# 32x32 block transposes on DVE, V expanded on chip and a new instruction order in an embedding, attention and feed-forward kernel

## The chip, the cores and the metric

The kernel runs on one core of a Trainium2 chip. The metric is the device time of one execution in microseconds (us), the lower the better. The core has a matrix engine (PE, with its weight loads shown apart as PEld), a vector engine (DVE), a scalar engine (ACT), a general engine (POOL) and a synchronisation engine (SP), each of which works through its own queue of instructions in order; semaphores tie the queues together. Data moves between DRAM and on-chip memory by DMA, which SP, ACT and POOL issue.

## The reference

One transformer layer on 4096 tokens (16 positions of 256 sequences) of width 256. Attention has 16 heads of 16, over the 16 positions of one sequence; LayerNorm has no learned parts.

```python
h = take(W, x, axis=1) moved to the last axis + b
a = layernorm(h)
q, k, v = per head from a @ in_proj_weight.T + in_proj_bias
attn = softmax(q @ k.T * 0.25)
h = h + (attn @ v) @ out_proj_weight.T + out_proj_bias
z = layernorm(h)
h = h + gelu(z @ ternary(W1).T + b1) @ ternary(W2).T + b2
```

`ternary(w)` is -1, 0 or 1: the weight over the mean of its magnitudes, rounded and clipped.

## The kernel before, in words

**Tiling.** The tokens are cut into 16 chunks of 256 (`NC`, `CT`), each two tiles of 128 rows (`T`). The loop over stages `s` carries out the attention of chunk `s`, the projections of chunk `s+1`, the second LayerNorm of chunk `s-1` and the first LayerNorm of chunk `s+2` or so. The feed-forward part works on blocks of two chunks (512 tokens): from stage 3 on, odd stages hold the first product of a block (`up`, eight steps `f` of four matmuls of 512 columns, then Gelu) and even stages the second (`down`). The last block stands after the loop. So the steady rhythm is a pair of stages, one up and one down. Projections use f16 high and low parts of activations and weights (three products for one), scores and contexts are in f32.

**Attention of a chunk.** PE writes the scores of all heads for groups of 32 queries and 32 keys (two sequences, the cross terms masked) into two PSUM banks; DVE takes the maxima (`softmax_top`, L416) and subtracts them (L420); ACT takes exponentials (`exponentials`, L674); PE turns the probabilities with eight f32 transposes of 128x128 through PSUM (`turn_probs`, L863); ACT copies them to SBUF (`turned_probs`, L711); PE multiplies them with `v_x` (`contexts`); DVE divides by the sums, which come from columns of a constant (`scale_context`, L426 and L432); PE turns the contexts (`turn_context`, L888); ACT and DVE split them into a high and a low f16 part (`high_context` L717, `low_context` L442); PE multiplies with the output weights (`attn_out`) and DVE adds the result to `hid` (`residual`, L384).

**V.** `v_x` holds V in a block-diagonal form, one block per head of a group of four, zero elsewhere. ACT empties V from PSUM (`values`, L704), SP writes it to DRAM (`values_out`, L235) and reads it back into the blocks with four DMAs (`values_in`, L246).

**LayerNorms and transposes.** DVE takes statistics (L349, L390), POOL the power -0.5 (L292 to L304), DVE normalises (L365, L404), ACT makes the high parts (L662, L668), DVE the low parts (L378, L410), and SP turns both by DMA transposes (`n1_turned` L217, `n2_turned` L228). Chunks 0 and 1 are turned by PE (L964) instead, with high and low parts made by ACT (L732) and DVE (L372).

**Feed-forward.** `gelu` on ACT (L726) reads a bank of PSUM and writes one of four `act` buffers; DVE makes the f16 high part (L529, a cast) and the low part (L531, a subtraction) in `parts`; `down_pair` multiplies them; DVE adds to `hid` in `finish` (L540, at the end L549). Ups use banks 6 and 7 by turns, downs the same two. DVE makes the ternary weights in stages 1 and 2 (`ternary`, L450 and L453) after sums of magnitudes (L503).

**Order.** It is written out by hand: the queue of each engine is a loop over `s` with calls of these helpers, with the waits inside them. PE's matmuls are all issued from the helper at L789, so its rows are told apart by their tiles. In PE's queue for a feed-forward stage the part after the turned probabilities reads:

```python
                elif n is not None:
                    down_pair(n, 0, 0)
                    contexts(s)
                    down_pair(n, 0, 1)
                    turn_context(s)
                    down_pair(n, 1, 0)
                    down_pair(n, 1, 1)
                    attn_out(s)
```

POOL gathers the rows of the table into `hid` (`gather`, L284) and adds the two biases by accumulating DMAs (L311, L316).

Of the kernel before, what the change touches and what calls it, by code (L numbers as in the profile page):

```python
# [29 lines left out]
VW = (HQ + 1) * HD  # L30
# [17 lines left out]
BANK_K, BANK_Q, BANK_V = 2, 3, 5  # L48
BANK_CT = BANK_ON = 4
BANK_FF = 6  # L50
ACT_BUFS = 4


def build(nc, idx, table, rows, cols, wq, wk, wv, wo, w1, w2, ident, mask_l, mask_r, v_dram, out):
    with ExitStack() as ctx:
# [3 lines left out]
        def sem(name):  # L59
# [28 lines left out]
        part_sum = sb("part_sum", [P, 2, 16])  # L88
# [16 lines left out]
        n1_t = sb("n1_t", [P, 2, 2 * KT, CT], F16)  # L105
# [4 lines left out]
        v_x = sb("v_x", [P, 2, T * G, HQ + 1, NH // HQ, HD])  # L110
# [4 lines left out]
        row_inv = sb("row_inv", [P, HALVES, NBLK, HQ])  # L115
        ctx_n = sb("ctx_n", [P, T, E])
        ctx_hi = sb("ctx_hi", [P, KT, CT], F16)
        ctx_lo = sb("ctx_lo", [P, KT, CT], F16)
        act = sb("act", [P, ACT_BUFS, BT * P])
# [7 lines left out]
        ps_ctx = ps[:, 0:HALVES, 0:NBLK * VW].rearrange("p r (j x) -> p r j x", j=NBLK)  # L127
# [8 lines left out]
        n1_landed = [sem(f"n1_landed{i}") for i in range(2)]  # L136
        vx_landed = [sem(f"vx_landed{i}") for i in range(2)]
        y_stored = [sem(f"y_stored{i}") for i in range(2)]
        n2_landed, vw_landed = sem("n2_landed"), sem("vw_landed")
# [7 lines left out]
        (abs_part, abs_ready, abs_total, limit_ready, below_ready, tern_ready) = (  # L147
            sem(n) for n in ("abs_part", "abs_ready", "abs_total", "limit_ready", "below_ready", "tern_ready"))
# [7 lines left out]
        (k_done, q_done, v_done, kx_ready, qs_ready, vs_ready) = (  # L156
            sem(n) for n in ("k_done", "q_done", "v_done", "kx_ready", "qs_ready", "vs_ready"))
        (scores_done, max_done, shift_done, exp_done, pt_done, pts_ready, ctx_done, inv_done, ctxn_ready, ct_done,
         ctxhi_ready, ctxlo_ready, attn_done, h1_ready) = (
            sem(n) for n in ("scores_done", "max_done", "shift_done", "exp_done", "pt_done", "pts_ready", "ctx_done",  # L160
                             "inv_done", "ctxn_ready", "ct_done", "ctxhi_ready", "ctxlo_ready", "attn_done",
                             "h1_ready"))
        (up_done, gelu_done, hi_done, lo_done, down_done, y_ready) = (
            sem(n) for n in ("up_done", "gelu_done", "hi_done", "lo_done", "down_done", "y_ready"))
# [7 lines left out]
        def chunk(c):  # L172
            return slice(c * T * E, (c + 1) * T * E)

# [11 lines left out]
        def after_feed_forward(s):  # L186

            return up_block(s - 1) is not None or down_block(s - 1) is not None
# [6 lines left out]
        def _(sp):  # L195
# [10 lines left out]
            sp.wait_ge(gathered[0], 16 * T)  # L206
            sp.dma_start(w12[:, 0, :], w1).then_inc(wff_landed[0], 16)
# [4 lines left out]
            def n1_turned(c):  # L212

                sp.wait_ge(n1lo_ready, c - 1)
                sp.wait_ge(v_done, c - 1)
                for t in range(T):
                    sp.dma_start_transpose(n1_t[:, c % 2, :, t * P:(t + 1) * P],  # L217
                                           n1_parts[:, c % 2, t].rearrange("p l e -> p (l e)"))\
                        .then_inc(n1_landed[c % 2], 16)
# [11 lines left out]
            def values_out(c):  # L231
                sp.wait_ge(vs_ready, c + 1)
                if c >= 2:
                    sp.wait_ge(vx_landed[c % 2], 64 * (c // 2))
                sp.dma_start(v_dram[c % 2].rearrange("(t p) e -> p t e", p=P), v_sb[:, c % 2]).then_inc(vw_landed, 16)  # L235

            def values_in(c):

                sp.wait_ge(vw_landed, 16 * (c + 1))
# [4 lines left out]
                by_class = v_dram[c % 2].rearrange("(g k) (a x) -> a k g x", k=32, a=HQ)  # L244
                for a in range(HQ):
                    sp.dma_start(v_x[32 * a:32 * a + 32, c % 2, :, a].rearrange("p g b d -> p g (b d)"), by_class[a])\  # L246
                        .then_inc(vx_landed[c % 2], 16)
# [7 lines left out]
            for s in range(-1, NC):  # L255
# [3 lines left out]
                if s >= 0 and live(s + 2):  # L259
                    n1_turned(s + 2)  # L260
                if live(s + 1):
                    values_out(s + 1)
# [4 lines left out]
                if live(s + 1):  # L267
                    values_in(s + 1)
# [11 lines left out]
        def _(pool):  # L280
# [43 lines left out]
            deviation1(0)  # L324
            deviation1(1)
            gather(2)
            add_output_bias(0)
            deviation1(2)
            gather(3)
            add_output_bias(1)  # L330
            gather(4)
            for s in range(NC + 1):
                if live(s - 1):
                    deviation2(s - 1)
                if live(s + 2):
                    add_output_bias(s + 2)
                if live(s - 1):
                    add_down_bias(s - 1)
                if live(s + 3):
                    deviation1(s + 3)  # L340
                if live(s + 5):
                    gather(s + 5)

        @block.vector
        def _(dve):
# [12 lines left out]
            def normalise1(c):  # L358
# [3 lines left out]
                if c >= 3:  # L362
                    dve.wait_ge(n1hi_ready, c - 2)
# [17 lines left out]
            def residual(c):  # L381
                dve.wait_ge(bo_added[c % 4], 16 * (c // 4 + 1))
                dve.wait_ge(attn_done, c + 1)
                nc.vector.scalar_tensor_tensor(hid[:, chunk(c)], ps[:, BANK_ON, :], o_down[:], hid[:, chunk(c)],  # L384
# [38 lines left out]

            def scale_context(c):
# [661 lines left out]
```

## Time and profile before

| | us |
|---|---|
| median of 3 runs | 360.23 (358.88 to 360.61) |
| the profiled execution's own time | 358.08 |
| its span, first to last instruction | 356.3 |
| PE busy | 298.0 (84%) |
| PE weight loads busy | 222.5 (62%) |
| DVE busy | 255.5 (72%) |
| ACT busy | 204.9 (57%) |
| POOL busy | 123.1 (35%) |

Times in rows are in microseconds from the span's start, unless marked ns. A group of instructions is told by its line, engine, operation, output and inputs with their shapes (partitions x elements), the count, busy time and mean duration. What stands after an arrow is what ended the idle time before an instruction. The granted clock of PE is a share of its full speed of 2.4 GHz.

### The profile page before, as it was taken

To read this page: it belongs to the slowest core of one execution; us is meant where nothing else is said; L and a number is where in the kernel's file an instruction comes from. 1 tells how busy PE (TensorE), PEld (TensorE's weight loads), DVE (VectorE), ACT (ScalarE), POOL (GpSimd) and SP (SyncE) were. 2 spreads that over 40 slices of the span, in tenths; PEclk is the share of its full clock that TensorE was granted. 3 is DMA by queue.
4 is the path that set the end of the run, shared out by engine and by line. 5 is a ranking of instruction groups with operands and counts; after the bars stand their busy time and mean duration, and the time that the engine had idled before them with its cause. 6 is when DMAs were issued, how large, how long until landed. Compare 5 with 4: busy or idle time off the path is not lost.

```text
span 356.3 us, 9773 instructions
## 1 busy us (share of the span) xinstructions
PE 298.0 (84%) x4000; PEld 222.5 (62%) x4000; DVE 255.5 (72%) x532; ACT 204.9 (57%) x345; POOL 123.1 (35%) x133
## 2 busy tenths in 40 slices
PE   8634739595989999889988998899889989598996
PEld 8523638474747774778567856785578558464645
DVE  7645545888889588867887688768776776639382
ACT  1117532745597549763986398548864886354060
POOL 3536740726352626171707180614040302021100
PEclk9958857878999999999999999999999999969899
DMA  7843990849392949295938886668257573521401
GB/s 264 222 161 59 198 158 2 149 91 195 62 196 35 180 120 192 37 175 125 178 62 160 138 140 71 121 149 131 49 109 130 101 80 63 118 31 29 90 29 60
DMA packets 72076, 41.51 MB, mean 117 GB/s; under 512 B 52448, under 2 KB 64992, under 8 KB 71776
## 3 DMA queue, kind: packets, MB, share of 16 engines
q1 hardware_dynamic: 61952, 27.43, 35.1%
q0 software_dynamic: 9216, 12.59, 25.7%
q10 hardware_dynamic: 864, 0.88, 0.7%
q8 instruction: 31, 0.51, 0.7%
q14 instruction: 13, 0.11, 0.1%
HBM read 20.43 MB, written 8.39 MB: 81 GB/s over the span
## 4 chain that ended last, share of the span: by engine, by line
PE 48%; DVE 18%; ACT 16%; issue 10%; DMA 6%; POOL 1%; SPq 1%; ACTq 0%; DVEq 0%; POOLq 0%
PE ps L789 43%; ACT k_x L695 7%; ACT act L726 3%; DVE w L529 3%; DMA hid<-in_table,idx_sb 3%; DVE shifted L420 2%; DVE row_max L416 2%; PE ps L863 2%; PE ps L888 2%; DVE w L531 2%; DVE stats L349 2%; ACT prob_t L711 1%; POOL hid L284 1%; DMA v_x<-v_dram 1%; ACT n_parts L662 1%
## 5 line engine op out<-in xcount | busy, mean ns | idle before, releaser
L789 PE MATMUL ps<-t,w 128*128 128x256 bf16 x512 | 63.5, 278 | 9.5 <-DVE w L531 9.3
L789 PE MATMUL ps<-n_t,t 128*128 128x512 f16 x256 | 62.8, 385 | 6.8 <-ACT act L726 6.4
L300 POOL TENSOR_SCALAR var<-mom 128x2 f32<-128x2 f32 x16 | 8.8, 551 | 163.4 <-DVE mom L396 163.4
L789 PEld LDWEIGHTS ps<-t,w 128*128 128x128 f16 x512 | 49.0, 99 | 21.0 <-DVE w L531 13.7
L695 ACT ACTIVATE k_x<-ps,cols_sb,k_down 128x256 f32<-128x256 f32 x128 | 61.7, 578 | 0.0
L284 POOL DMA_INDIRECT hid<-in_table,idx_sb x32 | 54.3, 1697 | 12.8 <-issue 7.6
L726 ACT ACTIVATE act<-ps,cols_sb 128x512 f32<-128x512 f32 x64 | 42.5, 703 | 16.0 <-PE ps L789 15.5
L531 DVE TENSOR_TENSOR w<-act,w 128x512 f16<-128x512 f32 x64 | 44.3, 692 | 2.2
L789 PE MATMUL ps<-n_t,w_hi 128*128 128x256 f16 x256 | 40.4, 283 | 6.3 <-DVE n_t L372 6.3
L789 PEld LDWEIGHTS ps<-n_t,t 128*128 128x128 bf16 x256 | 22.6, 98 | 36.8 <-ACT act L726 14.7
L681 ACT ACTIVATE q_t<-ps,cols_sb,w_down 128x256 f32<-128x256 f32 x32 | 16.3, 560 | 34.1 <-PE ps L789 34.1
L789 PEld LDWEIGHTS ps<-n_t,w_hi 128*128 128x128 f16 x256 | 24.9, 101 | 12.7 <-DVE n_t L372 6.7
L529 DVE CAST w<-act 128x512 f16<-128x512 f32 x64 | 27.4, 428 | 7.1 <-ACT act L726 7.1
L674 ACT ACTIVATE prob<-shifted 128x1024 f32<-128x1024 f32 x16 | 16.9, 1058 | 26.9 <-DVE shifted L420 25.8
L416 DVE TENSOR_REDUCE row_max<-ps 128x32 f32<-128x1024 f32 x16 | 19.6, 1223 | 12.5 <-PE ps L789 12.5
L789 PE MATMUL ps<-v_x,prob_t 128*32 128x80 f32 x1024 | 23.0, 247 | 5.3 <-DMA v_x<-v_dram 2.7
L789 PEld LDWEIGHTS ps<-v_x,prob_t 128*32 128x32 f32 x1024 | 20.1, 118 | 10.9 <-issue 8.0
L789 PE MATMUL ps<-n_t,w_lo 128*128 128x256 f16 x128 | 25.0, 278 | 0.0
L711 ACT ACTIVATE prob_t<-ps 128x1024 f32<-128x1024 f32 x16 | 16.4, 1022 | 12.3 <-PE ps L863 12.3
L863 PE MATMUL ps<-id_sb,prob 128*128 128x128 f32 x128 | 17.6, 283 | 4.5 <-ACT prob L674 4.5
L789 PE MATMUL ps<-k_x,q_t 64*32 64x128 f32 x1024 | 21.3, 308 | 0.0
L316 POOL DMA_DIRECT2D hid<-in_rows x16 | 14.4, 898 | 17.1 <-DVE n L404 16.2
(88 smaller groups left out, 504.4 us busy)
## 6 DMA issues: line engine op xcount, KB each, us to landing
hid<-in_rows SPq DMA_DIRECT2D x16, 256.0 KB, 5.2
hid<-bo_all POOLq DMA_DIRECT2D x16, 256.0 KB, 4.1
v_dram<-v_sb SPq DMA_DIRECT2D x16, 256.0 KB, 4.3
v_x<-v_dram SPq DMA_DIRECT2D x64, 64.0 KB, 3.3
hid<-in_rows POOLq DMA_DIRECT2D x16, 256.0 KB, 5.4
out<-y SPq DMA_DIRECT2D x14, 256.0 KB, 3.2
w<-in_w SPq DMA_DIRECT2D x2, 1024.0 KB, 7.9
n_t<-n_parts SPq DMA_TRANSPOSE x60, 4.5
```

Source lines behind the costliest of these rows:

```text
L284: nc.gpsimd.indirect_dma_start(hid[:, tile(c, t)], None, table, bass.IndirectOffsetOnAxis(ap=idx_sb[:, c * T + t:c * T + t + 1], axis=0), ...
L316: nc.gpsimd.dma_start(hid[:, chunk(c)], rows[:, ROW_B2, :], accum_op=ALU.add)\
L416: nc.vector.tensor_reduce(row_max[:], by_head, X, ALU.max).then_inc(max_done, 1)
L529: nc.vector.tensor_copy(act_hi[:, f, :], act[:, slot, :]).then_inc(hi_done, 1)
L531: nc.vector.tensor_tensor(act_lo[:, f, :], act[:, slot, :], act_hi[:, f, :], ALU.subtract)\
L674: nc.scalar.activation(prob[:], shifted[:], ACT.Exp, scale=SCALE).then_inc(exp_done, 1)
L681: last = nc.scalar.activation(q_t[:, c % 2, g, :], ps[:, BANK_Q, g * CT:(g + 1) * CT], ACT.Identity, bias=cols_sb[:, COL_BQ + g:COL_BQ + g ...
L695: last = nc.scalar.activation(k_x[:, c % 2, g, h, :], ps[:, BANK_K, g * CT:(g + 1) * CT], ACT.Identity, bias=cols_sb[:, col:col + 1], scal ...
L711: nc.scalar.activation(prob_t[:], ps_scores, ACT.Copy).then_inc(pts_ready, 1)
L726: nc.scalar.activation(act[:, (n - 1) % ACT_BUFS, :], ps[:, bank, :], ACT.Gelu, bias=cols_sb[:, COL_B1 + f:COL_B1 + f + 1]).then_inc(gelu_ ...
L789: return nc.tensor.matmul(o, l, r, start=start, stop=stop)
L863: last = nc.tensor.transpose(ps[:, r, j * BW:(j + 1) * BW], prob[:, r, j * BW:(j + 1) * BW], id_sb[:])
```

## The change

- Probabilities are turned by one DVE instruction per chunk, `nc.vector.transpose`, which turns each 32x32 block of a 128x1024 tile by itself; the transposes of PE and the copy of ACT go. Rows are then (group of 32 tokens, key), so contexts are computed by head: the output of head `h` of a group of four lands at partitions 32h, and `v_x` is block-diagonal over groups of 32 tokens, with the head as innermost index.
- The contexts are divided in one DVE instruction and turned by a second DVE transpose (128x512) to `ctx_t` in SBUF, which ACT and DVE then split. The output weights are permuted on the host to match.
- `v_x` is filled from `v_sb` by four DMAs from SBUF to SBUF (`values_placed`); the DRAM buffer goes. ACT zeroes `v_x` at the start.
- Ups use banks 4 to 7, and so do downs, one bank for 128 tokens, in halves of four `f` (`down_half`). Queries, values and the output projection share bank 3 from chunk 3 on.
- `act` has eight buffers; for `f` from 4 on ACT makes the high part (`high_part`), for `f` below 4 DVE still does.
- Sums of magnitudes go from DVE to ACT (`Abs` with an accumulated output); a half of the first `k_x` copies goes from ACT to DVE (`first_keys`).
- `n1_t` has three buffers, and n1 is normalised and turned one stage earlier. W1 and W2 are loaded after the gathers of chunk 1.
- The order of all queues is new.

The core of the diff:

```diff
-BANK_K, BANK_Q, BANK_V = 2, 3, 5
-BANK_CT = BANK_ON = 4
+BANK_K = 2
+BANK_Q = 3
+BANK_UP = 4
 BANK_FF = 6
-ACT_BUFS = 4
+ON_ACT = 4
+W_ORDER = (1, 0, 2, 3)
...
-        n1_t = sb("n1_t", [P, 2, 2 * KT, CT], F16)
+        n1_t = sb("n1_t", [P, 3, 2 * KT, CT], F16)
-        v_x = sb("v_x", [P, 2, T * G, HQ + 1, NH // HQ, HD])
+        v_x = sb("v_x", [P, 2, T, G, VW, NH])
...
+        def bank_out(c):
+            return BANK_UP if c < 3 else BANK_Q
+        def bank_v(c):
+            return BANK_UP + 1 if c == 0 else BANK_Q
...
             sp.wait_ge(gathered[0], 16 * T)
+            sp.wait_ge(gathered[1], 16 * T)
             sp.dma_start(w12[:, 0, :], w1).then_inc(wff_landed[0], 16)
...
+            def values_placed(c):
                 sp.wait_ge(vs_ready, c + 1)
                 if c >= 2:
                     sp.wait_ge(ctx_done, c - 1)
                 else:
                     sp.wait_ge(v_ones_ready, 1)
+                for g in range(G):
+                    rows32 = slice(32 * g, 32 * g + 32)
+                    sp.dma_start(v_x[rows32, c % 2, :, g, 0:HD, :].rearrange("p t x h -> p t (x h)"),
+                                 v_sb[rows32, c % 2]).then_inc(vx_landed[c % 2], 16)
...
+            def turn_probs(c):
+                dve.wait_ge(exp_done, c + 1)
+                nc.vector.transpose(prob_t[:].rearrange("p r n -> p (r n)"), prob[:].rearrange("p r n -> p (r n)"))\
+                    .then_inc(probt_ready, 1)
...
+            def turn_context(c):
+                dve.wait_ge(ctxn_ready, c + 1)
+                if c >= 1:
+                    dve.wait_ge(ctxlo_ready, c)
+                nc.vector.transpose(ctx_t[:].rearrange("p t k n -> p (t k n)"),
+                                    ctx_n[:].rearrange("p t n d -> p (t n d)")).then_inc(ctxt_ready, 1)
```

DVE's stage now reads:

```python
                softmax_top(s)
                if 1 <= s <= 3:
                    residual(s - 1)
                elif s >= 4:
                    normalise2(s - 1)
                turn_probs(s)
                if s == 0:
                    normalise1(2)
                    output_bias()
                    low_weight(3)
                    low_part1(2)
                elif s <= 3:
                    statistics2(s - 1)
                    aggregate2(s - 1)
                elif n is not None:
                    parts(n, 4)
                    parts(n, 5)
                else:
                    low_part2(s - 1)
                scale_context(s)
                turn_context(s)
                if m is not None:
                    parts(m, 0)
                if n is not None:
                    parts(n, 6)
                low_context(s)
                if n is not None:
                    parts(n, 7)
                if 1 <= s <= 3:
                    normalise2(s - 1)
                if s == 0:
                    statistics1(3)
                    aggregate1(3)
                if s == 1:
                    limits()
                if m is not None:
                    parts(m, 1)
                if live(s + 3):
                    normalise1(s + 3)
                if 1 <= s <= 3 or n is not None:
                    low_part2(s - 1)
                if s >= 3:
                    residual(s)
                    statistics2(s)
                    aggregate2(s)
                if live(s + 4):
                    statistics1(s + 4)
                if live(s + 3):
                    low_part1(s + 3)
                if live(s + 4):
                    aggregate1(s + 4)
                for j in ternary_at.get(s, ()):
                    ternary(j)
                if m is not None:
                    parts(m, 2)
                    parts(m, 3)
                if n is not None:
                    finish(n, 0)
                    finish(n, 1)
```

ACT's stages: without feed-forward, exponentials, queries, values, first keys, high part of the contexts, second keys (in stage 0 then the magnitudes); in a down stage queries, exponentials, four `high_part`, high part of n2, values, high part of the contexts, both keys, high part of n1; in an up stage queries, exponentials, high part of n2, values, Gelu 0 and 1, high part of the contexts, Gelu 2, first keys, Gelu 3, second keys, high part of n1, Gelu 4 to 7. PE's stage:

```python
                scores(s)
                if 1 <= s <= 3:
                    attn_out(s - 1)
                if s == 1:
                    pe.wait_ge(abs_ready, 2)
                    mm(ps[:, BANK_FF, 0:2], ones[:], abs_sum[:], True, True).then_inc(abs_total, 1)
                if live(s + 1):
                    queries(s + 1)
                    keys(s + 1)
                    values(s + 1)
                if m is not None:
                    up(m, 0)
                    if s == NC - 1:
                        for f in range(1, 4):
                            up(m, f)
                elif n is not None:
                    down_half(n, 0, 0)
                contexts(s)
                if m is not None:
                    for f in range(4 if s == NC - 1 else 1, 7 if s == NC - 1 else 4):
                        up(m, f)
                elif n is not None:
                    down_half(n, 1, 0)
                    down_half(n, 0, 1)
                if s >= 3:
                    attn_out(s)
                if m is not None:
                    for f in range(7 if s == NC - 1 else 4, FB):
                        up(m, f)
                elif n is not None:
                    down_half(n, 1, 1)
```

## Rows read from the trace of the kernel before

**Rows 1.** Stretches: start:end, us, busy of PE, PEld, DVE, ACT, POOL; PE clock, DMA.

```profile
0.00:37.29 37.29, 22.56 (x204) 19.63 (x205) 21.07 (x47) 10.27 (x19) 18.38 (x21) 0.82 0.62 179
37.29:56.52 19.23, 11.47 (x188) 9.36 (x187) 8.96 (x15) 8.29 (x15) 8.79 (x8) 0.68 0.86 146
56.52:73.51 16.99, 12.70 (x204) 10.07 (x203) 14.51 (x33) 8.76 (x16) 7.53 (x8) 0.80 0.62 109
73.51:89.87 16.36, 12.07 (x203) 9.65 (x202) 14.02 (x30) 8.75 (x16) 7.58 (x8) 0.85 0.73 132
127.09:163.63 36.54, 33.66 (x490) 24.91 (x489) 28.45 (x61) 25.57 (x43) 15.62 (x16) 1.00 0.77 132
127.09:308.23 181.14, 167.81 (x2440) 124.58 (x2438) 138.91 (x290) 127.23 (x214) 60.94 (x67) 1.00 0.67 114
308.23:356.30 48.07, 37.58 (x280) 24.21 (x280) 29.00 (x59) 16.10 (x22) 4.24 (x6) 0.89 0.24 57
```

**Rows 2.** Groups by form on DVE and ACT: busy us, mean ns, idle before.

```profile
L531 DVE TENSOR_TENSOR w<-act,w 128x512 f16<-128x512 f32 x64 | 44.3, 692 | 2.2
...
L529 DVE CAST w<-act 128x512 f16<-128x512 f32 x64 | 27.4, 428 | 7.1 <-ACT act L726 7.1
...
L420 DVE TENSOR_TENSOR shifted<-ps,row_max 128x1024 f32<-128x1024 f32 x16 | 19.6, 1224 | 0.5
...
L674 ACT ACTIVATE prob<-shifted 128x1024 f32<-128x1024 f32 x16 | 16.9, 1058 | 26.9 <-DVE shifted L420 25.8
L711 ACT ACTIVATE prob_t<-ps 128x1024 f32<-128x1024 f32 x16 | 16.4, 1022 | 12.3 <-PE ps L863 12.3
...
L404 DVE TENSOR_SCALAR n<-hid,mom,rstd 128x256 f32<-128x256 f32 x32 | 11.7, 408 | 3.1 <-POOL rstd L304 3.1
...
L662 ACT ACTIVATE n_parts<-n 128x512 f16<-128x512 f32 x14 | 8.6, 616 | 0.0
```

**Rows 3.** PE's timeline in a steady down stage: start us, us, instruction.

```profile
149.69 1.04 PE L863 MATMUL ps<-id_sb,prob 128*128 128x128 f32 x8
...
153.88 1.32 PE L789 MATMUL ps<-v_x,prob_t 128*32 128x80 f32 x64
155.12 1.92 PE L789 MATMUL ps<-t,w 128*128 128x256 bf16 x16
156.88 0.60 PE L888 MATMUL ps<-id_sb,ctx_n 128*128 128x128 f32 x4
```

**Rows 4.** Timelines of DVE, ACT, PE and POOL at the start.

```profile
21.52 0.75 DVE L349 BATCH_NORM_STATS2 stats<-hid 128x6 f32<-128x256 f32 x2 [4.82 <-DMA hid<-in_table,idx_sb]
...
23.11 0.68 DVE L372 TENSOR_TENSOR n_t<-ps,n_t 128x512 f16<-128x512 f32 x1
...
17.61 0.60 ACT L732 ACTIVATE n_t<-ps 128x512 f16<-128x512 f32 x1 [1.92 <-PE ps L964]
...
34.83 0.63 PE L789 MATMUL ps<-mr_bf,ml_bf 64*32 64x512 bf16 x8 [4.74 <-ACT k_x L695]
...
11.58 1.55 POOL L284 DMA_INDIRECT hid<-in_table,idx_sb  x1 [0.30 <-issue]
```

**Rows 5.** DMA issues: count, KB each, median us from issue to landing.

```profile
v_x<-v_dram SPq DMA_DIRECT2D x64, 64.0 KB, 3.3
...
hid<-in_table,idx_sb POOLq DMA_INDIRECT x32, 5.2
```

**Rows 6.** A piece of the chain that ended last, at the start: start us, us.

```profile
23.85 4.49 PE ps L789 x24
```

**Rows 7.** DVE's timeline in stage 1: the first ternary instruction.

```profile
68.48 0.69 DVE L450 TENSOR_SCALAR below<-w,neg_limit 128x512 bf16<-128x512 f32 x1
```

**Rows 8.** Timelines of PE and DVE in the tail.

```profile
311.85 1.97 PE L863 MATMUL ps<-id_sb,prob 128*128 128x128 f32 x8 [3.68 <-ACT prob L674]
...
337.55 7.07 PE L789 MATMUL ps<-n_t,t 128*128 128x512 f16 x32
...
331.70 0.69 DVE L410 TENSOR_TENSOR n_parts<-n,n_parts 128x512 f16<-128x512 f32 x1 [0.70 <-ACT n_parts L668]
```

More of the change, by code:

```diff
@@ L580, in _ @@
             nc.vector.tensor_copy(mr_bf[:], mr_sb[:]).then_inc(masks_ready, 1)
+            low_turned1(0)
+            statistics1(1)
+            aggregate1(1)
+            low_weight(2)
+            first_keys()
+            normalise1(1)
+            dve.wait_ge(v_cleared, 1)
+            for g in range(G):
+                last = nc.vector.memset(v_x[32 * g:32 * g + 32, :, :, g, HD, :], CTX_ONES)
+            last.then_inc(v_ones_ready, 1)
+            low_turned1(1)
             statistics1(2)
@@ L623, in _ @@
                 if m is not None:
-                    for f in range(1, 6):
-                        parts(m, f)
-                if down_block(s) is not None:
-                    finish(down_block(s), 0)
-                    finish(down_block(s), 1)
-            residual(NC - 1)
-            statistics2(NC - 1)
-            aggregate2(NC - 1)
-            parts(LAST - 1, 6)
-            parts(LAST - 1, 7)
+                    parts(m, 2)
[3 more added lines that the diff above has]
+                    finish(n, 1)
+            for f in range(4, FB):
+                parts(LAST - 1, f)
             normalise2(NC - 1)
@@ L748, in _ @@
                     queries(s + 1)
-                    exponentials(s)
-                else:
-                    exponentials(s)
+                    if s == 0:
+                        high_part1(2)
+                    values(s + 1)
+                    keys(s + 1, 0)
+                    high_context(s)
+                    keys(s + 1, 1)
+                    if s == 0:
+                        magnitudes(0)
+                        magnitudes(1)
+                    else:
+                        high_part2(s - 1)
@@ L781, in _ @@
                         nc.scalar.activation(warm[:], ones[:, 0:1], ACT.Exp)
+            for f in range(ON_ACT, FB):
+                high_part(LAST - 1, f)
             high_part2(NC - 1)
@@ L814, in _, with project @@
             part_pairs = ((w_hi, 0), (w_hi, 1), (w_lo, 0))
-            def project(c, i, bank):
+            def project(c, i, banks):
                 for g in range(KT):
@@ L927, in up, with down @@
                 last.then_inc(up_done, 1)
-            def down(m, t, bank, at):
-                for f in range(FB):
+            def down(m, t, fs):
+                for f in fs:
                     if t == 0:
```

506 lines of the change are left out of this document (235 added, 271 removed).

## The prediction

> **What bounds the kernel now.** I first cut the run at the starts of softmax maxima (DVE, L416), since every stage has one: stage 0 at 37.29 us, stage 3 (first feed-forward block) at 89.87, stage 5 at 127.09, stage 15 at 308.23 [rows 1]. So there are five stretches: the start, three stages without feed-forward, a first up/down pair, five steady pairs, and the tail. In the steady pair of 36.54 us PE is busy 33.66, DVE 28.45, ACT 25.57, at a full clock (1.00, the 2.4 GHz level). So there PE is close to the bound, and DVE has 8.1 us of slack. In stages 0 to 2 no engine is full and PE's granted clock is 0.68 to 0.85; in the tail it is 0.89. Second, the groups by form give the durations [rows 2], and PE's timeline of a steady stage the matmul blocks [rows 3]. Third, the timeline of the start shows two holes: DVE sits 4.82 us before chunk 1's statistics with chunk 0's low part queued behind it, and PE waits 4.74 us for all eight k_x copies of ACT [rows 4].
>
> **Steady pairs, engine by engine.** PE loses the transposes of probabilities (1.04) and contexts (0.60) per chunk [rows 3]: 33.66 - 2 x 1.64 = 30.4. ACT loses the copy of turned probabilities (1.022) per chunk and gains four casts per block: 25.57 - 2.04 + 4 x 0.616 = 26.0 [rows 2]. DVE loses four casts (0.428) and gains per chunk a transpose of 128x1024 and one of 128x512. No transpose of DVE is in the trace. Bounds: SBUF to SBUF at the rate of the cast (0.428 for 512, so about 0.7 for 1024), and twice the one-element rate of L420 and L531 (2.45 and 1.38). I take 1.22 and 0.69, L420's and L531's own durations, as f32 elements in and out like theirs. DVE: 28.45 - 1.71 + 2 x 1.91 = 30.6. (The Trainium skill, "Vector Engine (DVE) Microarchitecture Reference", 3.8, says that the transpose sustains one element per cycle and lane; the sum by that is the one taken.) So DVE becomes the busiest engine by a hair over PE, and its own waits decide the pair. I walk its queue in the new order:
> - Exponentials to transpose: ACT needs 1.06, DVE fills it with normalise2 (two of 0.408, overlapping, about 0.65 in all [rows 2]): with the signals between the engines it waits 0.5, in both stages.
> - Transpose to contexts to scaling: PE needs 1.32 [rows 3]. In the up stage one subtraction (0.69) covers it: 0.7 left. In the down stage two cover it, but PE's values and first half-down end 0.25 late: 0.3.
> - ctx_hi on ACT 0.6 is covered by parts() in both (0.05 left). The low part of n1 comes behind ACT's high part, which stands after both key copies: 0.4 in the up stage.
> - Down stage: the second half of the downs needs the last low part of DVE, then 16 matmuls with 8 of them behind that wait (about 1.1 of 1.92) and the 12 of the output projection, about 1.3: DVE waits 1.2 before the residual.
> Waits 3.7 in all: 30.6 + 3.7 = 34.3 per pair, 2.2 less than 36.54. PE: 30.4 of 34.3 busy.
> Five pairs: -11.0; the last one has less DVE work than in steady state (no next chunk to normalise), before as well as after, and as DVE is now the bound I count 1.4 more: **-12.4**, 181.1 becomes 168.7. The first pair, 37.2 (127.09 - 89.87), goes to 35.9 (its up stage 18.7, its down stage 17.2, with residual(2) still inside): **-1.3**.
>
> **New waits.** Queries, values and output projection now share bank 3, so PE holds values(s+1) until ACT has emptied the queries, with contexts(s) queued behind: in the ff stages ACT takes the queries first, 1 us, hidden by the keys' matmuls (up) or costing the 0.25 above (down). Queries(s+2) wait for the residual of DVE, over 3 us early in my timetable. Ups and downs on banks 4 to 7 wait for finish(), which ends about 2 us ahead of the first up.
>
> **V on chip, SP and POOL.** One hop in place of a write to DRAM (5 issues become 4 on SP). A v_x copy lands in 3.3 us [rows 5]; V is needed over 10 us after its copy starts, so nothing in steady state. n1's transposes move to the end of a stage and one chunk earlier; a third n1_t buffer frees them, and SP is blocked at most until DVE's last low part, which is 4 us before its next store. POOL's deviation2 runs a stage's end earlier and is off the path; its gathers come first. Cost 0, under DVE; without that cover a 1 us deviation per stage shows.
>
> **Start.** Chunk 0's low part no longer queues behind chunk 1's gather: 18.3, right after ACT's high part, in place of 23.11 [rows 4]. W1/W2 now wait for gather 1, issued at 11.58; with the gathers' median landing of 5.2 [rows 5] it is there by 16.8 and not at 21.5, before DVE wants it (18.9). Zeroing v_x moves to an idle ACT, no gain: PE's warm-up ends later. Then PE runs keys, queries and values of chunk 0 from 18.9: 24 such matmuls took 4.49 at a rising clock [rows 6], 12 more 1.3 at full clock, and with chunk 1's transposes (0.5) it is at 25.2; half of the first k_x copies on DVE removes the 4.74 wait: scores(0) run from 25.2 to 26.6, maximum at about 27.5, as DVE has chunk 2's statistics before it. **-9.8**.
>
> **Stages 0 to 2.** Part of that is given back. DVE gains 1.9 per stage of transposes and 0.7 to 1.4 of bias and weight work in stage 0, and loses the two sums of magnitudes (2048 elements, about twice L420 each) to ACT, where two passes of 2048 (twice 1.06 each) delay exp(1) and the PE's abs matmul behind scores(1). Here exp goes ahead of the queries on ACT, so values and then contexts come after exp and queries: DVE waits about 2 us per stage for contexts. Stage 0 takes 18.7 (before 19.2). In stages 1 and 2 the eight ternary pieces still end the stage on DVE, four in 5.03 (from 68.48 to 73.51 [rows 1, 7]): work 14.51 + 1.91 for the transposes + 0.3 of other moves = 16.7, + 0.5 + 2 = 19.2 each, where they took 17.0 and 16.4 [rows 1]. Stretch: 57.1 for 52.6, **+4.6**.
>
> **Tail.** Before, PE idles 3.68 us ahead of the last transposes and then runs them in 1.97 where 1.04 was usual [rows 3, 8]; DVE has the low part of n2 at 331.70 + 0.69 = 24.2 after the last maximum, PE starts the last ups at 337.55, 29.3 after it [rows 8]. After: no PE transposes, four ups go before contexts(15), the last two casts are ACT's: low part at 18 to 19.5, + 5.2 for the DMA transposes (the 5.2 from 332.4 to 337.55) = 24.6. From there on PE paces eight ups and DVE the last part as before, 18.8. **-5.0**.
>
> **Sum.** -9.8 + 4.6 - 1.3 - 12.4 - 5.0 = -23.9. The profiled execution took 358.08 (span 356.3), so 334.2; the median of the runs, 360.23, is 2.15 above it: **336.3**.
>
> **Rivals.**
> *Clock falls in the steady pairs* (chance 0.20). PE would idle some 1.8 us ahead of contexts in an up stage where it now has gaps near 1. Stages 0 to 2 had gaps and clocks of 0.68 to 0.85 [rows 1]; at the end 3.68 halved it. Against: four ups follow at once. If about 4 us of PE work per pair runs at the 1.2 GHz level, half of the extra lands on the path, some 2 us: the pair stays at 36.4. 336.3 + 6 x 2 = 348.
> *Contexts' moving operand is strided* (0.13). v_x holds 16 heads innermost, so a head's 68 columns lie 64 bytes apart; before, 16 values lay together. No row shows a strided stream. If every column costs twice, contexts go from 1.32 to 2.64, with DVE waiting for all of it: 16 x 1.32 = 21, so 357. For less: 68 columns where there were 80. Nearest row is contexts' own, so 0 is my value. The Trainium skill ("Advanced Engine Details and Errata", SBUF Cachelines) says that accesses which each go to another 16-byte line are penalised; by that rule this rival would hold.
> *DVE's transposes run at half rate* (0.12), the case on the other side: in turn_probs() and turn_context() 1.91 becomes 3.82 per stage, on the bounding engine, 16 x 1.91 = 30.6: 367. It decides from an extra 1.5 us per stage on (23.9 / 16).
> *Transposes as fast as casts* (0.07): 1.12 in place of 1.91, 16 x 0.8 = 12.6: 324.
>
> **Numbers.** The forecast itself has 0.48. The range goes from the fast transposes (324) to just past the strided stream (358); the half-rate case and mixtures of the clock with the stride lie outside, some 0.16. About 0.5% is what a measurement of this kernel can tell from no change, 358.4 to 362.0: faster takes the forecast, the clock, the fast transposes and most of the stride, 0.81; same 0.06 (stride in full, or with some of the clock); slower 0.13.
>
> **What would show it.** First maximum near 27.5; stage 3's near 85; a pair near 34.3 with DVE over 88% busy; transposes of 1.2 and 0.7 on DVE; contexts at 1.3; last ups starting 25 after the last maximum. A transpose above 2 us, a clock under 0.9 between stages 5 and 15, or a pair of 36 would make the prediction wrong; so would DVE waits at contexts over 2 us.

## The result and the profile after

The changed kernel takes 349.6 us (348.77 to 349.83, four runs), the kernel before in the same comparison 360.18 us (358.88 to 360.61, four runs): a ratio of 0.971, 95% interval 0.968 to 0.974, so 10.6 us less. The forecast was 336.3, 23.9 less. Direction and range hold; 13.3 us of the gain are missing. The profiled execution took 349.83 with a span of 348.0, and the forecast stood at 334.2 for that one.

First the stretches of the changed kernel, cut at softmax maxima as in [rows 1] (columns as there):

```profile
0.00:27.20 27.20, 21.95 (x210) 19.22 (x211) 15.07 (x48) 12.38 (x16) 13.53 (x16) 0.87 0.75 222
27.20:45.12 17.92, 10.98 (x191) 8.65 (x189) 11.75 (x25) 11.78 (x19) 12.70 (x13) 0.81 0.81 146
45.12:66.34 21.22, 14.00 (x201) 10.44 (x198) 16.06 (x35) 7.99 (x15) 13.28 (x14) 0.76 0.90 133
66.34:87.43 21.09, 12.12 (x189) 9.49 (x190) 15.57 (x32) 8.89 (x17) 7.62 (x8) 0.84 0.52 83
87.43:125.37 37.94, 31.69 (x452) 22.55 (x450) 31.28 (x65) 24.43 (x43) 15.34 (x18) 0.96 0.60 98
125.37:161.52 36.15, 32.38 (x466) 23.95 (x464) 29.70 (x59) 25.33 (x45) 14.48 (x17) 1.00 0.65 118
125.37:303.80 178.43, 160.49 (x2310) 118.71 (x2308) 143.87 (x273) 125.77 (x223) 51.32 (x63) 1.00 0.53 99
303.80:348.00 44.20, 32.86 (x268) 20.96 (x266) 26.71 (x49) 18.73 (x29) 3.30 (x4) 1.00 0.26 60
```

The start is 10.1 us shorter. In the steady pair (36.15 where it took 36.54) PE's busy time fell by only 1.3, not by the 3.3 that its transposes took, and DVE, forecast as the engine that sets the pace, is busy for 82% of it (29.70 of 36.15).

The groups by form say which instruction is dear (busy us, mean ns, idle time before):

```profile
L863 PE MATMUL ps<-v_x,prob_t 128*32 128x68 f32 x1024 | 35.2, 305 | 8.0 <-DVE prob_t L446 8.0
...
L446 DVE STREAM_TRANSPOSE prob_t<-prob 128x1024 f32<-128x1024 f32 x16 | 19.9, 1246 | 8.3 <-ACT prob L718 8.3
L463 DVE STREAM_TRANSPOSE ctx_t<-ctx_n 128x512 f32<-128x512 f32 x16 | 11.4, 711 | 0.5
...
L451 DVE RECIPROCAL row_inv<-ps 128x32 f32<-128x32 f32 x16 | 5.7, 357 | 29.6 <-PE ps L863 29.6
```

DVE's new transposes cost what was taken for them: 1.246 and 0.711. But DVE idles 29.6 us in all before the first instruction that reads the contexts. The timelines of PE and DVE in stages 1, 2 and a steady pair, and of PE in the tail, show where (in brackets the idle time before, and what ended it):

```profile
52.23 2.17 PE L863 MATMUL ps<-v_x,prob_t 128*32 128x68 f32 x64
70.88 1.03 PE L863 MATMUL ps<-w_hi,n_t 128*128 128x256 f16 x4 [4.57 <-ACT q_t L725]
75.83 0.36 DVE L451 RECIPROCAL row_inv<-ps 128x32 f32<-128x32 f32 x1 [3.73 <-PE ps L863]
...
130.36 2.21 PE L863 MATMUL ps<-v_x,prob_t 128*32 128x68 f32 x64 [1.46 <-DVE prob_t L446]
132.64 0.36 DVE L451 RECIPROCAL row_inv<-ps 128x32 f32<-128x32 f32 x1 [1.85 <-PE ps L863]
150.67 0.36 DVE L451 RECIPROCAL row_inv<-ps 128x32 f32<-128x32 f32 x1 [1.31 <-PE ps L863]
157.23 0.75 DVE L404 SCALAR_TENSOR_TENSOR hid<-ps,o_down,hid 128x512 f32<-128x512 f32 x1 [1.49 <-PE ps L863]
...
329.35 7.08 PE L863 MATMUL ps<-n_t,t 128*128 128x512 f16 x32 [1.54 <-DMA n_t<-n_parts]
```

The 64 matmuls of a chunk's contexts take 2.21 us at the full clock, where the kernel before needed 1.32 for 64 matmuls with more columns (80, not 68) [rows 3]. DVE waits for them 1.85 us in the up stage and 1.31 in the down stage, against 0.7 and 0.3 in the forecast: 2.16 more per pair, and the pair is 1.85 above its forecast of 34.3.

### The profile page after: what moved, and what is told of

Read it like the earlier page. It is cut to its first block, busy times and chain, and to the rows that moved or that the text cites. A ratio compares the mean times of both kernels' runs of the same rounds, so it can differ in the third digit from the quotient of the medians.

```text
span 348.0 us, 9342 instructions
## 1 busy us (share of the span) xinstructions
PE 284.1 (82%) x3808; PEld 210.0 (60%) x3808; DVE 260.3 (75%) x516; ACT 210.0 (60%) x362; POOL 117.1 (34%) x133
## 4 chain that ended last, share of the span: by engine, by line
PE 35%; DVE 32%; ACT 20%; issue 10%; DMA 1%; SPq 0%; POOL 0%; DVEq 0%; ACTq 0%; POOLq 0%
PE ps L863 35%; ACT k_x L739 6%; ACT act L765 4%; DVE row_max L436 3%; DVE shifted L440 3%; DVE ctx_n L455 3%; DVE ctx_t L463 3%; DVE w L552 2%; DVE prob_t L446 2%; ACT q_t L725 2%; ACT prob L718 2%; DVE y L561 2%; DVE hid L404 2%; DVE row_inv L451 2%; DVE stats L410 2%
## 5 line engine op out<-in xcount | busy, mean ns | idle before, releaser
L863 PE MATMUL ps<-n_t,t 128*128 128x512 f16 x256 | 60.0, 383 | 5.2 <-DVE hid L404 2.3
L739 ACT ACTIVATE k_x<-ps,cols_sb,k_down 128x256 f32<-128x256 f32 x124 | 59.1, 573 | 3.0 <-PE ps L863 3.0
L863 PE MATMUL ps<-v_x,prob_t 128*32 128x68 f32 x1024 | 35.2, 305 | 8.0 <-DVE prob_t L446 8.0
L863 PEld LDWEIGHTS ps<-v_x,prob_t 128*32 128x32 f32 x1024 | 30.6, 131 | 14.1 <-issue 14.1
L323 POOL DMA_DIRECT2D hid<-bo_all x16 | 15.6, 996 | 53.4 <-DVE n L385 50.3
L863 PE MATMUL ps<-w_hi,n_t 128*128 128x256 f16 x128 | 21.1, 292 | 11.4 <-ACT q_t L725 11.0
L863 PEld LDWEIGHTS ps<-n_t,w_hi 128*128 128x128 f16 x256 | 24.6, 100 | 7.7 <-DVE n_t L392 2.2
L451 DVE RECIPROCAL row_inv<-ps 128x32 f32<-128x32 f32 x16 | 5.7, 357 | 29.6 <-PE ps L863 29.6
L312 POOL TENSOR_SCALAR var<-mom 128x2 f32<-128x2 f32 x16 | 3.9, 247 | 67.7 <-DVE mom L416 67.7
L446 DVE STREAM_TRANSPOSE prob_t<-prob 128x1024 f32<-128x1024 f32 x16 | 19.9, 1246 | 8.3 <-ACT prob L718 8.3
L755 ACT ACTIVATE ctx_hi<-ctx_t 128x512 f16<-128x512 f32 x16 | 10.1, 630 | 24.4 <-DVE ctx_t L463 24.4
```

The lines of the kernel that those rows point to most:

```text
L323: nc.gpsimd.dma_start(hid[:, chunk(c)], bo_all[:], accum_op=ALU.add).then_inc(bo_added[c % 4], 16)
L446: nc.vector.transpose(prob_t[:].rearrange("p r n -> p (r n)"), prob[:].rearrange("p r n -> p (r n)"))\
L451: nc.vector.reciprocal(row_inv[:], ps_heads[:, :, :, HD]).then_inc(inv_done, 1)
L739: last = nc.scalar.activation(k_x[:, c % 2, g, h, :], ps[:, BANK_K, g * CT:(g + 1) * CT], ACT.Identity, bias=cols_sb[:, col:col + 1], scal ...
L863: return nc.tensor.matmul(o, l, r, start=start, stop=stop)
```

## The experiments

**What makes the contexts slow.** In the change a matmul of the contexts reads 68 values of `v_x` (its moving operand) on each partition, 64 bytes apart, and writes to PSUM in four runs of 17. My theory was the step of that read, the distance from one value to the next (the rival to which the prediction gave 0.13). Others are the output's runs, and the shape itself, 68 columns into 32 partitions. One kernel each takes away the first and the second:

```diff
+            def flat_heads(par, t, head):
+                flat = v_x[:, par, t].rearrange("p g x h -> p (g x h)")
+                return flat[:, head * G * VW:(head + 1) * G * VW].rearrange("p (g x) -> p g x", g=G)
...
-                                          v_x[:, par, t, :, :, (k * HALVES + r) * HQ + h], True, True)
+                                          flat_heads(par, t, (k * HALVES + r) * HQ + h), True, True)
```

> The changed kernel with one edit in contexts: the 68 values of a head are read from v_x as one contiguous run of 68, where they lay 64 bytes apart; the PSUM output, the weights, the copies into v_x and all other instructions stay. v_x is filled with a large constant in place of zeros at the start, so that the sums are not zero. The heads are mixed up by this: contexts are not computed. Theory S (the stride of the moving operand makes contexts slow): the 64 matmuls of a chunk take about 1.1 to 1.3 us in place of 2.2, a pair of stages about 36.15 - 2 x 0.9 = 34.4, the run about 349.6 - 16 x 0.9 = 335. Theory O (the PSUM output, in runs of 17 that are 34 apart, makes them slow): contexts stay at 2.2 and the run at 349.6. Theory W (neither: 32 weights by head, or the order): also 349.6.

```diff
+        ps_runs = ps[:, 0:T, 0:NX * VW].rearrange("p t (k r g x) -> p t k r g x", k=KT, g=G, r=HALVES)
...
-                                last = mm(ps_places[32 * h:32 * h + 32, t, k, :, r, :], prob_t[:, r, at:at + 32],
+                                last = mm(ps_runs[32 * h:32 * h + 32, t, k, r, :, :], prob_t[:, r, at:at + 32],
```

> The changed kernel with one edit in contexts: the PSUM output of a head is one contiguous run of 68 values, where it was four runs of 17 that start 34 apart; the operand stays strided by 64 bytes. The division then reads the contexts in another order, so tokens are mixed up: contexts are put in wrong places. Theory S: contexts stay at 2.2 us per chunk, the run at 349.6. Theory O: contexts at 1.1 to 1.3 us, the run near 335. Theory W: 2.2 and 349.6.

PE's timeline of a steady up stage, first with the flat operand:

```profile
125.77 1.15 PE L864 MATMUL ps<-v_x,prob_t 128*32 128x68 f32 x64 [1.46 <-DVE prob_t L446]
```

and with the flat output:

```profile
130.09 2.21 PE L865 MATMUL ps<-v_x,prob_t 128*32 128x68 f32 x64 [1.46 <-DVE prob_t L448]
```

The flat operand takes the block to 1.15 us, the pair to 34.05 and the kernel to 334.29 (ratio to the kernel before 0.935, 0.930 to 0.939). The flat output leaves the block at 2.21 and the kernel at 350.2 (0.978, 0.974 to 0.982). So it is the read, and neither output nor shape. The constant that fills `v_x` in flat_operand is not the reason either: the next runs hold it too, and two of them stay slow.

**Where the price sets in.** The same kernel as flat_operand with values 8, 16 and 32 bytes apart, one run each (the edit for 16, against flat_operand):

```diff
-                return flat[:, head * G * VW:(head + 1) * G * VW].rearrange("p (g x) -> p g x", g=G)
+                return flat[:, head:head + G * VW * 4:4].rearrange("p (g x) -> p g x", g=G)
```

> As flat_operand (contexts are not computed: the matmuls read a v_x filled with one constant), but the 68 values of a matmul lie 8 bytes apart. If the price goes by how many values of a 16-byte line are used, two are used here and the block of 64 contexts takes what runs of 2 took, 1.31 to 1.35 us, the pair 34.4. If it is the step itself that costs (values not side by side), the block takes 2.2 us and the pair 36.2.

> As flat_operand, the values 16 bytes apart: each in another 16-byte line. By the lines: the block takes 2.2 us, as at 64 bytes, the pair 36.2. If the price grows with the distance, less than 2.2.

> As flat_operand, the values 32 bytes apart. By the lines: 2.2 us, as at 16 and 64 bytes. If the price grows with the distance: between the block of 16 bytes and 2.2.

PE's timeline at 8 bytes:

```profile
127.00 1.26 PE L864 MATMUL ps<-v_x,prob_t 128*32 128x68 f32 x64 [1.46 <-DVE prob_t L446]
```

and at 16 bytes:

```profile
130.87 2.17 PE L864 MATMUL ps<-v_x,prob_t 128*32 128x68 f32 x64 [1.46 <-DVE prob_t L446]
```

| bytes from value to value | 4 | 8 | 16 | 32 | 64 (the change) |
|---|---|---|---|---|---|
| block of 64 contexts, us | 1.15 | 1.26 | 2.17 | 2.19 | 2.21 |
| steady pair, us | 34.05 | 34.22 | 36.08 | 36.15 | 36.15 |

The price comes all at once and does not grow with the distance: little at 8 bytes (0.11), all of it at 16, nothing more beyond. Nothing between 8 and 16 bytes was run, and no type but f32. The Trainium skill ("Advanced Engine Details and Errata", SBUF Cachelines) states that two hits on a 16-byte line are needed to absorb the access latency. These runs agree with that: two values of a line are used at 8 bytes, one from 16 on. So does runs_of_2 below, where every other step is 124 bytes long and the block stays at 1.31 to 1.35.

**The mend.** In two kernels 2 or 4 values of a head lie together in `v_x` and the heads come after, so the whole computation stays. Rows of V's weight are permuted on the host to match, and the column of constants becomes as wide as a run (72 or 80 columns in all):

```diff
-VW = HD + 1
+RUN = 4
+VW = HD + RUN
...
-        v_x = sb("v_x", [P, 2, T, G, VW, NH])
+        v_x = sb("v_x", [P, 2, T, G, VW // RUN, NH, RUN])
...
-                                          v_x[:, par, t, :, :, (k * HALVES + r) * HQ + h], True, True)
+                                          v_x[:, par, t, :, :, (k * HALVES + r) * HQ + h, :], True, True)
...
-    w_v = w_in[:, 2].transpose(1, 0, 2).reshape(E, E)
+    w_v = w_in[:, 2].reshape(NH, HD // RUN, RUN, E).transpose(1, 0, 2, 3).reshape(E, E)
```

> The changed kernel with V stored so that two values of a head lie together (8 bytes) and the next two 128 bytes on; 72 columns a head in place of 68, since the column of sums becomes two. The whole computation is kept, the columns of the V weights are permuted on the host, the copies into v_x keep their 1 KB runs. Theory S: if a run of 8 bytes is enough, contexts take 1.2 to 1.3 us and the run is near 335; if each jump costs, contexts are between 1.3 and 2.2, since there are half as many jumps: 1.7, and the run 342. Theories O and W: contexts at 2.2 to 2.35 (72 for 68 columns), the run 349.6 to 352. The Trainium skill ("Advanced Engine Details and Errata", SBUF Cachelines) says that two hits on a line of 16 bytes are needed for full rate; by that rule two values together are enough.

> As the run with two values together, but four values of a head lie together (16 bytes), the next four 256 bytes on; 80 columns a head, as many as in the kernel before. The whole computation is kept. Theory S: contexts at the 1.32 us of the kernel before, a pair near 34.4, the run near 349.6 - 16 x 0.88 = 335.5, which is also what I had forecast for the change (336.3) when I took contexts at their old duration. Theories O and W: contexts at 2.2 x 80 / 68 = 2.6, the run near 356.

Runs of 2 give 337.63 us (ratio 0.940, 0.936 to 0.945), runs of 4 give 338.09 (0.941, 0.937 to 0.946); the pair is 34.38 in both. The stretches of runs_of_4:

```profile
0.00:28.13 28.13, 23.00 (x210) 19.93 (x211) 15.76 (x48) 13.03 (x16) 14.12 (x17) 0.88 0.73 214
28.13:87.87 59.74, 35.52 (x572) 26.78 (x570) 43.29 (x89) 28.54 (x51) 33.08 (x33) 0.77 0.75 121
87.87:124.04 36.17, 29.78 (x457) 21.42 (x456) 31.32 (x64) 24.47 (x44) 15.39 (x18) 1.00 0.63 103
124.04:293.57 169.53, 151.59 (x2310) 111.00 (x2308) 143.91 (x274) 125.76 (x223) 51.31 (x63) 1.00 0.58 104
293.57:336.90 43.33, 33.28 (x268) 21.01 (x266) 26.80 (x49) 18.73 (x29) 3.30 (x4) 0.96 0.27 61
```

and its timeline in a steady pair:

```profile
130.40 0.36 DVE L452 RECIPROCAL row_inv<-ps 128x32 f32<-128x32 f32 x1 [0.94 <-PE ps L864]
138.25 0.69 DVE L399 TENSOR_TENSOR n_parts<-n,n_parts 128x512 f16<-128x512 f32 x1 [0.25 <-ACT n_parts L707]
147.56 0.36 DVE L452 RECIPROCAL row_inv<-ps 128x32 f32<-128x32 f32 x1 [0.41 <-PE ps L864]
154.12 0.75 DVE L405 SCALAR_TENSOR_TENSOR hid<-ps,o_down,hid 128x512 f32<-128x512 f32 x1 [1.49 <-PE ps L864]
163.41 1.31 PE L864 MATMUL ps<-v_x,prob_t 128*32 128x80 f32 x64 [1.46 <-DVE prob_t L447]
```

Contexts are back at 1.31, and DVE's waits for them at 0.94 and 0.41: each 0.9 less than in the change, as the block is. The output still goes to PSUM in four runs, of 20 here, and the block takes as long as that of the kernel before with one run of 80 (1.32).

**The same price in the old order.** If the step costs PE, it should cost the kernel before too:

```diff
+            def spread(par, t, g, i):
+                flat = v_x[:, par].rearrange("p j a b d -> p (j a b d)")
+                first = (t * G + g) * 150 + i * 4
+                return flat[:, first:first + 16 * (HQ + 1) * HD:16].rearrange("p (h d) -> p h d", d=HD)
...
-                                          prob_t[:, r, at:at + 32], v_x[:, par, t * G + g, :, k * HALVES + r, :],
+                                          prob_t[:, r, at:at + 32], spread(par, t, g, k * HALVES + r),
```

> The kernel before, with one edit: contexts read their 80 columns from v_x 64 bytes apart in place of five runs of 16 values; v_x is filled with a large constant at the start in place of zeros. Contexts are not computed by this. Theory S: the 64 matmuls of a chunk take 1.32 x 2.2 / 1.15, about 2.5 us, in this order of work too; PE is near the bound here, so 16 x 1.2 = 19 us more than 360, about 379. If the slow stream came from the new order or from 32 weights by head, contexts stay at 1.32 and the run at 360.

It takes 370.95 us (two runs), a ratio of 1.034 (1.028 to 1.040). Rows of PE's timeline, and the stretches from the first pair on:

```profile
160.23 2.40 PE L789 MATMUL ps<-v_x,prob_t 128*32 128x80 f32 x64
...
328.06 1.09 PE L863 MATMUL ps<-id_sb,prob 128*128 128x128 f32 x8 [3.68 <-ACT prob L674]
```

```profile
92.48:132.40 39.92, 37.36 (x498) 28.09 (x496) 29.04 (x62) 25.67 (x43) 14.76 (x16) 0.98 0.67 121
132.40:324.44 192.04, 178.71 (x2440) 134.84 (x2438) 138.91 (x290) 128.33 (x214) 60.40 (x67) 1.00 0.59 108
324.44:370.50 46.06, 34.64 (x280) 22.49 (x280) 29.00 (x59) 16.11 (x22) 4.24 (x6) 1.00 0.24 57
```

The block went from 1.32 to 2.40 and the pair from 36.54 [rows 1] to 38.67, all of it on the path. The whole rose by 11.7 (the profiled spans differ by 14.2: 370.5 less 356.3) and not by the 19 expected. I had counted 1.2 for each of 16 chunks. The six pairs do show it: 2.7 more in the first and 10.9 in the other five, 1.13 for each of their 12 chunks. What is missing lies outside the pairs. Stages 0 to 2 rose by 1.1 in all (53.70 for 52.58). The tail fell by 2.0; its clock was 1.00 here and 0.89 in the kernel before [rows 1], and no run shows why. In the first and the last chunk of the kernel before, the block's granted clock was 0.50 and 0.55 and it took 2.36 and 2.27 us with the old layout, so that the step could add only 0.1 and 0.2 there (the last section). The start, which has no contexts, came out 1.5 longer.

**What else stood over the forecast.** With the contexts mended, stages 0 to 2 still take 59.74 us where 57.1 were forecast. In those stages ACT takes the exponentials ahead of the queries, and the row at 70.88 above shows PE waiting 4.57 us for these queries, with the values and the contexts queued behind. Theory: this order makes DVE's long wait there, 2.97 in stage 2 of runs_of_4:

```profile
76.27 0.36 DVE L452 RECIPROCAL row_inv<-ps 128x32 f32<-128x32 f32 x1 [2.97 <-PE ps L864]
```

The edit, on top of runs_of_4:

```diff
                 if m is None and n is None:
-                    exponentials(s)
                     queries(s + 1)
+                    exponentials(s)
```

> The run with four values together, with one edit: in stages 0 to 2 ACT empties the queries before the exponentials and not after. Theory: what remains between forecast and runs in stages 0 to 2 (they took some 59.7 us in the run with four values together, where I had 57.1) is the chain exponentials, queries, values, contexts: PE waits 2.5 to 4.6 us there and runs the values at the lower clock. Then contexts come about 2 us earlier in stages 1 and 2 and 1 in stage 0, DVE's wait of 3.6 goes below 1.5, and the run is 4 to 5 us faster: 333.5. Rival: the ternary work of DVE ends these stages anyway and DVE's wait only moves: 338.

It takes 335.29 us (0.934, 0.929 to 0.939), 2.8 less than runs_of_4, whose interval (0.937 to 0.946) overlaps with this one a little, so the stretches have to carry the reading. Its stretches of stages 1 and 2, and of the first pair:

```profile
46.11:65.10 18.99, 12.40 (x203) 9.95 (x201) 16.14 (x35) 9.00 (x17) 13.05 (x14) 0.73 1.09 149
65.10:84.10 19.00, 10.62 (x178) 8.29 (x176) 15.56 (x31) 7.49 (x15) 7.62 (x8) 0.64 0.61 94
84.10:121.21 37.11, 31.67 (x460) 22.77 (x459) 31.21 (x64) 24.67 (x44) 15.34 (x18) 0.95 0.59 100
```

and two rows of its timeline:

```profile
70.09 2.36 PE L864 MATMUL ps<-v_x,prob_t 128*32 128x80 f32 x64 [3.96 <-DVE prob_t L447]
72.51 0.36 DVE L452 RECIPROCAL row_inv<-ps 128x32 f32<-128x32 f32 x1 [1.65 <-PE ps L864]
```

DVE's wait falls to 1.65, and stages 1 and 2 to 19.0 each (20.70 and 20.34 in runs_of_4). For stage 2 a second pair of kernels that differ by this edit alone shows the same: 19.00 in all_three, 20.53 in fill_waits, both below. For stage 1 it is not shown, since two kernels with the old order reach 19.03 (flat_operand) and 19.22 (fill_waits) there. In stage 1 of fill_waits PE waits only 1.42 for the queries, its clock stays at 1.00, and DVE's wait is 1.57:

```profile
50.98 0.61 PE L867 MATMUL ps<-w_hi,n_t 128*128 128x256 f16 x4 [1.42 <-ACT q_t L729]
53.78 0.36 DVE L452 RECIPROCAL row_inv<-ps 128x32 f32<-128x32 f32 x1 [1.57 <-PE ps L867]
```

With the queries first PE waits 3.96 for the turned probabilities instead, and its clock in stage 2 is lower (0.64). The first pair is 0.9 longer than in runs_of_4, but not by this order: it takes 37.01 in runs_of_2 without the edit, and 35.57 in all_three with it.

**DVE's waits in the steady pair.** If DVE's own waits set the pair, independent work put into them shortens it. Statistics of a later chunk go ahead of the scaling in the up stage, and the first `finish` ahead of the residual in the down stage (on top of runs_of_4):

```diff
                 else:
                     low_part2(s - 1)
+                    if live(s + 4):
+                        statistics1(s + 4)
...
+                if n is not None:
+                    finish(n, 0)
                 if s >= 3:
                     residual(s)
...
-                if live(s + 4):
+                if live(s + 4) and (s < 4 or n is not None):
                     statistics1(s + 4)
...
-                    finish(n, 0)
                     finish(n, 1)
```

> The run with four values together, with two moves in DVE's queue: the statistics of chunk s+4 go into the wait for contexts in up stages, and the first half of finish goes ahead of the residual in down stages. Work stays the same. Theory: in a steady pair DVE is the bound with its waits (30.6 of work and 3.8 of waits in 34.38), so that filling 0.7 and 0.6 of them takes 1.3 off a pair: 33.1, over six pairs 8 us: 330. Rival: PE or the chain through PE is the bound, and the pair stays at 34.4, the run at 338.

The pair is 33.76, 0.62 less where 1.3 were expected; the kernel takes 334.6 (0.932, 0.928 to 0.935). DVE's waits in its timeline:

```profile
129.09 0.36 DVE L452 RECIPROCAL row_inv<-ps 128x32 f32<-128x32 f32 x1 [0.28 <-PE ps L867]
...
136.92 0.69 DVE L399 TENSOR_TENSOR n_parts<-n,n_parts 128x512 f16<-128x512 f32 x1 [0.87 <-ACT n_parts L710]
...
152.78 0.75 DVE L405 SCALAR_TENSOR_TENSOR hid<-ps,o_down,hid 128x512 f32<-128x512 f32 x1 [0.69 <-PE ps L867]
```

The wait at the contexts fell by 0.66 (from 0.94), but DVE reaches the low part of n1 earlier and waits 0.62 longer there (0.87, from 0.25) for ACT's high part: the up stage won nothing. The wait at the residual fell by 0.8 (from 1.49), about what the pair won. So waits decide the pair where nothing else is late, and here ACT is late next.

**All of it together.**

> Four values together, queries first and both moves of DVE, the whole computation kept. If both theories hold the gains add: 338 - 4.5 - 8 = 325.5. If one rival holds, 330 or 333.5.

Runs of 4, the queries first and the filled waits give 332.62 us (330.73 to 333.45), a ratio of 0.928 (0.925 to 0.931), with the whole computation: the best version here. By the medians that is 17 us below the change, by the ratios about 15.5, since the kernel before took 360.18 in the one comparison and 359.26 in the other. It stays 7 above what was expected. Most of that is the pairs: the expected sum took 8 us for six of them, and they take 2.95 less than in runs_of_4 (202.75 for 205.70). For stages 0 to 2 it took 4.5, and the profile shows 4.0, in an execution that was the fastest of the four, 1.9 below their median. Its stretches of stages 1 and 2 together and of the five steady pairs:

```profile
44.74:82.98 38.24, 23.00 (x381) 18.44 (x379) 31.62 (x66) 16.82 (x32) 21.11 (x22) 0.69 0.88 121
...
118.55:285.73 167.18, 152.19 (x2315) 111.59 (x2314) 144.50 (x274) 125.78 (x223) 51.97 (x63) 1.00 0.61 107
```

## Why the prediction was right in direction and wrong in size

| stretch, us | forecast | change | runs_of_4 |
|---|---|---|---|
| start | 27.5 | 27.20 | 28.13 |
| stages 0 to 2 | 57.1 | 60.23 | 59.74 |
| first pair | 35.9 | 37.94 | 36.17 |
| five pairs | 168.7 | 178.43 | 169.53 |
| tail | 43.1 | 44.20 | 43.33 |

**The step that failed** is the price of the contexts' moving operand: "Nearest row is contexts' own, so 0 is my value". That row was of 80 columns in runs of 16 values side by side [rows 3], and so no row of a strided stream at all; the value between the bounds of 0 and 1.32 per chunk that the runs show is 0.89 at the full clock (2.21 against 1.32). By the two right-hand columns it cost 8.9 us in the five pairs, 1.8 in the first and 0.9 in the tail, each 0.87 to 0.89 per chunk, and 0.5 in stages 0 to 2: 12.0 of the 15.6 us by which the profiled execution is over its forecast. The 0.5 is made of two things. Stages 1 and 2 are 1.3 shorter in runs_of_4 (20.70 and 20.34 for 21.22 and 21.09), about what their blocks are shorter (1.57 and 1.45 for 2.17 and 2.22). Stage 0 is 0.8 longer, and not by the step: in the nine kernels with ACT's old order it took 17.6 to 18.7, in no order of the steps. The rival for it, at 357, had the mechanism and "DVE waiting for all of it" right, and was somewhat too dear: a block went to 2.21, not to the old 1.32 doubled, and 12.0 us of the 21 show. By the rule that stood beside it the time would have been 357, 7 above the measured one and nearer to it than 336.3.

**The second miss** is the wait in stages 0 to 2, "DVE waits about 2 us per stage for contexts". It was 3.73 at the row of 75.83, and 2.97 in the same stage of runs_of_4, so most of it is not the stride. The order of ACT was in the prediction, but PE's wait for the queries (4.57) was not followed to the clock: behind that wait four matmuls of the values take 1.03 us (the row at 70.88), behind a wait of 1.42 they take 0.61 (the row at 50.98), and contexts stand behind the values. With runs_of_4 stages 0 to 2 are 2.6 us over the forecast. Queries_first shows ACT's order as the cause in stage 2; why PE waits so much less in stage 1 of some kernels with the old order stays open. Stage 0 itself came out at 17.92 against 18.7.

**The start** was right: first maximum at 27.20 against 27.5. Between kernels that share all of it the start lies between 27.20 and 28.28, so no more can be read from it.

**Two terms of the sum** do not follow from their own working: 57.1 for 52.6 is 4.5 more, not 4.6, and 24.6 + 18.8 makes a tail of 43.4, not 43.1. Together that is 0.2 us, and nothing hangs on it.

**The steady pairs** were right but for the contexts: 34.38 in runs_of_4 against 34.3. Its waits are 0.48 twice, 0.94, 0.41, 0.25 and 1.49, in sum 4.05; forecast were 0.5 twice, 0.7, 0.3, 0.1, 0.4 and 1.2, 3.7. DVE's transposes, taken as 1.22 and 0.69, measured 1.246 and 0.711, which rules out both rivals about them (half rate, as fast as casts).

**The clock** stayed at 1.00 in all steady pairs, with PE idle 1.46 ahead of the contexts. The rival at 348 lies close to the measured time and is refuted all the same: its price was PE work at the 1.2 GHz level, and there is none in these pairs. That it lies close is luck. Nor did its premise, that "at the end 3.68 halved it", hold again: in before_strided the same wait of 3.68 is followed by the same transposes in 1.09 us (the row at 328.06) where they took 1.97 [rows 8].

**The tail** was right within 1.1 us. The last ups start at 329.35, 25.55 after the last maximum, where 24.6 were forecast; the 0.9 over it is the last chunk's contexts, for in runs_of_4 it is 24.64.

**DMA, POOL and the banks**, costed at nothing, show no wait in the steady pair: what ends the waits of DVE and of PE there is another engine in every row or, once, nothing that the profile shows, and never a DMA or POOL; with the contexts mended the pair leaves 0.1 us to explain.

## What to carry to other kernels

When a change moves an index to the innermost place of an operand's layout, look at what the matmul then reads: f32 values 16 bytes apart or more cost these contexts about 1 us a block (2.2 for 1.15 to 1.31), and two or four values kept together, by a permutation of the weights on the host, cost nearly nothing. A cost that no row of the trace shows should not be set to nothing because the nearest row, of another layout, is cheap; where a rule that speaks against the change can be undone by a cheap layout, price both. And filling a wait of the engine that sets the pace is worth only as much as the next late producer allows: half of it, here.

## What was not expected of the hardware

The time of the strided read does not follow PE's clock. These are the block of the change's first chunk and one of flat_operand, with 68 columns both, each as a row of PE's timeline and as a stretch of its own (the clock is the third figure from the end):

```profile
33.48 2.18 PE L863 MATMUL ps<-v_x,prob_t 128*32 128x68 f32 x64
...
33.48:35.66 2.18, 2.18 (x65) 1.91 (x64) 1.01 (x2) 2.08 (x5) 1.82 (x2) 0.50 0.14 23
```

```profile
71.10 2.04 PE L864 MATMUL ps<-v_x,prob_t 128*32 128x68 f32 x64
...
71.10:73.14 2.04, 2.04 (x65) 1.78 (x64) 0.00 (x0) 1.94 (x5) 1.86 (x2) 0.50 0.02 4
```

At a granted clock of 0.50, the 1.2 GHz level, the block takes 2.04 us with its values side by side and 2.18 with values 64 bytes apart. At 1.00 it takes 1.15 and 2.21. So the strided block is about as slow as the lower clock makes the flat one, whatever the clock is. Where the clock is low anyway, the step costs 0.14 us and not 1.06. In runs_of_4's layout it is the same: 1.31 at the full clock, 2.36 at 0.50 (the row at 70.09). This is one reason why the kernel before with the step lost 11.7 and not 19: two of its 16 blocks stood at about the lower clock already.
